# LayerNorm applies of the group loop: from VectorE subtract-multiply to ScalarE scale-and-bias

## The diff under test

In the group loop the six applies of a body, `(x - mean) * ry` on VectorE, become activations on ScalarE, `Identity(ry * x + shift)`, with `shift = -mean * ry` made by a tenth small step on VectorE. The finished x is applied at the end of step 3 as before, the context in step 4 (before: step 5), the next x in step 6 (before: step 7). ScalarE waits for the tenth step in step 3. A copy of one column is put ahead of two of the three applies. The applies ahead of the first group, and those of the last group's finished x, stay on VectorE.

```diff
--- before.py
+++ after.py
@@ -33,7 +33,7 @@
 NU = 8
 NFF = FF // P
 EPS = 1e-5
-LN_STEPS = 9
+LN_STEPS = 10
 POW_STEP = 5
 WO_T = H * DH // P
 
@@ -178,6 +178,7 @@
         moments = sb("moments", [P, 6, 2])
         var = sb("var", [P, 6])
         minus_half = sb("minus_half", [P, 6])
+        shift = sb("shift", [P, 6])
         rt = sb("rt", [P, 6])
         ry = sb("ry", [P, 6])
 
@@ -825,6 +826,17 @@
                     act.wait_ge(pv_filled, u)
                 act.activation(pT[0][:, :], t_ps[:, :], ACT.Copy).then_inc(pTh_done, 1)
 
+            def normalized(tiles, dst, col, done):
+
+                for i, t in enumerate(tiles):
+                    at = slice(col + i, col + i + 1)
+                    ins = act.activation(dst[:, i, :], t, ACT.Identity, bias=shift[:, at], scale=ry[:, at])
+                ins.then_inc(done, 1)
+
+            def x_tiles(g):
+
+                return [xs[:, bass.ds(g * 2 + i, 1), :].rearrange("p a n -> p (a n)") for i in range(2)]
+
             def hidden_high(s, g, first, last):
 
                 u = g * NU + s
@@ -873,6 +885,18 @@
                         split_hi(HI_SLOT[s])
                     if s < NU and not (first and s == 0):
                         hidden_tanh(s, g, first, last)
+                    if s == 3:
+                        act.wait_ge(ln_step, ln_base(g + 1) + LN_STEPS)
+                    if s in (3, 6) and not first:
+                        act.activation(gates_in[:, 1:2], gates[:, 1:2], ACT.Copy)
+                    if s == 3 and not first:
+                        normalized(x_tiles(g - 1), xn[:, 0:2, :], 4, x1norm_done)
+                    if s == 4 and not last:
+                        normalized([ct[:, i, :] for i in range(2)], xn[:, 2:4, :], 0, cnorm_done)
+                    if s == 6 and not last:
+                        if not first:
+                            act.wait_ge(row_copied, g + 1)
+                        normalized(x_tiles(g + 1), xn[:, 0:2, :], 2, xnorm_done)
                     if s in PARK_STEPS and not first and not last:
 
                         k = PARK_STEPS.index(s)
@@ -1037,13 +1061,15 @@
                     done = dve.tensor_tensor(rt[:, c], ry[:, c], ry[:, c], ALU.mult)
                 elif k == 7:
                     done = dve.scalar_tensor_tensor(rt[:, c], rt[:, c], -0.5, var[:, c], ALU.mult, ALU.mult)
+                elif k == 8:
+                    done = dve.scalar_tensor_tensor(ry[:, c], rt[:, c], 1.5, ry[:, c], ALU.add, ALU.mult)
                 else:
-                    done = dve.scalar_tensor_tensor(ry[:, c], rt[:, c], 1.5, ry[:, c], ALU.add, ALU.mult)
+                    done = dve.scalar_tensor_tensor(shift[:, c], moments[:, c, 0], -1.0, ry[:, c], ALU.mult, ALU.mult)
                 done.then_inc(ln_step, 1)
 
             def norm_apply(call, tiles, dst, col, done):
 
-                dve.wait_ge(ln_step, ln_base(call) + LN_STEPS)
+                dve.wait_ge(ln_step, ln_base(call) + LN_STEPS - 1)
                 for i, t in enumerate(tiles):
                     last = dve.tensor_scalar(dst[:, i, :], t, moments[:, col + i, 0:1], ry[:, col + i:col + i + 1],
                                              ALU.subtract, ALU.mult)
@@ -1136,10 +1162,11 @@
             dve.wait_ge(cols_filled, 1)
             dve.tensor_copy(cols[:, :, :], bank[0][:, 0:KT * NROW].rearrange("p (k n) -> p k n", k=KT)
                             ).then_inc(cols_done, 1)
-            for k in range(POW_STEP + 1, LN_STEPS):
+            for k in range(POW_STEP + 1, LN_STEPS - 1):
                 norm_step(0, k, 0, 4, 0, 0, None, None)
             norm_apply(0, x_tiles(0), xn[:, 0:2, :], 2, xnorm_done)
             norm_apply(0, [ct[:, i, :] for i in range(2)], xn[:, 2:4, :], 0, cnorm_done)
+            norm_step(0, LN_STEPS - 1, 0, 4, 0, 0, None, None)
             dve.wait_ge(cols_done, 1)
 
             def first_lo(dst, count, ready):
@@ -1218,10 +1245,6 @@
                         if not last:
                             dve.wait_ge(ctx_loaded, g * 16 + 32)
                         small_steps(2)
-                    if s == 7 and not last:
-                        if not first:
-                            dve.wait_ge(row_copied, g + 1)
-                        norm_apply(call, x_tiles(g + 1), xn[:, 0:2, :], 2, xnorm_done)
                     if s == 7 and not first:
                         choice_inverse(g - 1)
                     if s == 1:
@@ -1242,8 +1265,6 @@
                         attended_lo(u - 2)
                     if s == 3:
                         small_steps(1)
-                    if s == 5 and not last:
-                        norm_apply(call, [ct[:, i, :] for i in range(2)], xn[:, 2:4, :], 0, cnorm_done)
                     if s == 6 and not first:
                         take_logits(g - 1, mix_ps[mix_bank("GL", g, first, last)]).then_inc(mix_freed, 1)
                         dve.wait_ge(mix_freed, mix_index("GL", g, first, last) + 1)
@@ -1285,10 +1306,7 @@
                     if s == 2:
                         queries_lo(3, g, first, last, g)
                     if s == 3:
-                        small_steps(1)
-                    if s == 3 and not first:
-
-                        norm_apply(call, x_tiles(g - 1), xn[:, 0:2, :], 4, x1norm_done)
+                        small_steps(2)
                     if s == NU - 1 and not last:
                         transposed("TXx", g, first, last, g + 1)
                     if s == NU and not last:
```

## The program it belongs to

```python
x = x + tanh(g_xattn) * xattn(layernorm(x), ctx)     # 16 heads of 64, one shared k and v, and a SiLU feed-forward
x = x + tanh(g_ffn)   * ffn(layernorm(x))            # 8 experts, top 2, and a shared expert

def layernorm(x):
    m = mean(x, -1); v = var(x, -1)
    return (x - m) / sqrt(v + eps)
def xattn(x, ctx):
    xn, cn = layernorm(x) * ln_g + ln_b, layernorm(ctx) * cln_g + cln_b
    attn = softmax((xn @ Wq) @ k.T / 8)              # k, v = cn @ Wkv
    h, gate = split(xn @ Wff1)
    return (attn @ v) @ Wo + (silu(gate) * h) @ Wff2
def ffn(x):
    w, e = top2(softmax(x @ gate_w.T))
    return sum over the two experts of w * (silu(x @ up_w[e] + up_b[e]) @ down_w[e] + down_b[e]) + shared(x)
```

## The kernel as it stood

| | before |
|---|---|
| median of 3 runs | 525.65 us (522.88 to 527.71) |
| profiled execution, its own time | 525.86 us |
| its span | 523.8 us |
| busy PE / PEld | 494.2 (94%) / 480.6 (92%) |
| busy DVE / ACT / POOL | 387.3 (74%) / 327.5 (63%) / 304.7 (58%) |
| chain that ended last | PE 62%, DMA 11%, DVE 11%, issue 6%, POOL 4%, ACT 3% |
| granted clock, mean | 0.986 |

### Its profile

The page is one execution under the profiler, slowest core; times in us unless marked ns, Lnnn a source line. Parts: engine busy times, 40 slices in busy tenths (PEclk is TensorE's granted clock), DMA queues, the critical chain, the costliest instruction groups (busy, mean ns, idle before and its releaser), DMA issues.

```text
span 523.8 us, 13807 instructions
## 1 busy us (share of the span) xinstructions
PE 494.2 (94%) x3998; PEld 480.6 (92%) x3998; DVE 387.3 (74%) x1184; ACT 327.5 (63%) x1093; POOL 304.7 (58%) x349
## 2 busy tenths in 40 slices
PE   6989999999999999999999999999999989999970
PEld 5889999999999999999999999999997879999970
DVE  6667777788777778867887777687667698888860
ACT  2867656756665767576566656675676716767750
POOL 6688637445643855274456437553784444688883
PEclk9989999999999999999999999999999999999995
DMA  7920200021003000300210030004298985778863
GB/s 227 302 88 12 91 13 23 32 83 61 21 20 120 32 31 5 126 25 28 84 58 21 20 120 33 11 16 156 92 345 283 412 307 144 135 135 143 146 74 40
DMA packets 40470, 53.86 MB, mean 103 GB/s; under 512 B 4598, under 2 KB 34219, under 8 KB 39403
## 3 DMA queue, kind: packets, MB, share of 16 engines
q1 hardware_dynamic: 32400, 41.49, 24.1%
q0 software_dynamic: 8000, 11.86, 11.4%
q10 hardware_dynamic: 26, 0.01, 0.0%
HBM read 28.15 MB, written 25.21 MB: 102 GB/s over the span
## 4 chain that ended last, share of the span: by engine, by line
PE 62%; DMA 11%; DVE 11%; issue 6%; POOL 4%; ACT 3%; POOLq 1%; ACTq 0%; DVEq 0%
PE bank L1610 12%; PE bank L1611 11%; PE bank L1612 11%; DMA out_x<-norm_probs,th 9%; PE bank L1693 5%; PE bank L1705 4%; PE bank L1798 4%; PE bank L1788 4%; PE bank L1709 3%; PE bank L1696 3%; PE bank L1803 2%; DVE norm_probs L1048 2%; PE bank L1625 2%; DMA slot_rows<-spare,routing 1%; DVE nmax L1211 1%
## 5 line engine op out<-in xcount | busy, mean ns | idle before, releaser
L652 POOL TENSOR_TENSOR norm_probs<-norm_probs,rden 128x512 f32<-128x512 f32 x64 | 66.7, 1043 | 99.4 <-DVE rden L1261 99.0
L1610 PE MATMUL bank<-acts,weights 128*128 128x256 f32 x384 | 109.5, 285 | 0.0
L1611 PE MATMUL bank<-acts,weights 128*128 128x256 f32 x384 | 108.2, 282 | 0.0
L1612 PE MATMUL bank<-acts,weights 128*128 128x256 f32 x384 | 107.8, 281 | 0.0
L863 ACT ACTIVATE norm_probs<-bank,nmax 128x128 f32<-128x128 f32 x256 | 90.6, 370 | 15.9 <-DVE nmax L1211 15.4
L661 POOL TENSOR_TENSOR acts<-uf,acts 128x256 fp32r<-128x256 f32 x64 | 48.4, 757 | 56.5 <-ACT acts L834 56.4
L776 POOL DMA_INDIRECT out_x<-norm_probs,th x39 | 60.7, 1557 | 22.0 <-DMA out_x<-norm_probs,th 12.3
L1610 PEld LDWEIGHTS bank<-acts,weights 128*128 128x128 f32 x384 | 72.8, 190 | 0.1
L1612 PEld LDWEIGHTS bank<-acts,weights 128*128 128x128 f32 x384 | 72.7, 189 | 0.0
L1611 PEld LDWEIGHTS bank<-acts,weights 128*128 128x128 f32 x384 | 72.5, 189 | 0.0
L834 ACT ACTIVATE acts<-uf 128x256 fp32r<-128x256 f32 x64 | 26.8, 418 | 60.9 <-DVE uf L1201 60.7
(11 more groups left out here) (253 smaller groups left out, 1534.6 us busy)
## 6 DMA issues: line engine op xcount, KB each, us to landing
parked<-stage SPq DMA_DIRECT2D x12, 512.0 KB, 3.5
weights<-parked SPq DMA_DIRECT2D x6, 1024.0 KB, 9.9
slot_rows<-tf SPq DMA_DIRECT2D x8, 680.0 KB, 6.8
spare<-slot_rows SPq DMA_DIRECT2D x39, 136.0 KB, 3.3
xs<-in_x SPq DMA_DIRECT2D x8, 256.0 KB, 3.4
ct<-in_ctx SPq DMA_DIRECT2D x8, 256.0 KB, 2.7
stage<-in_L_ffn_up_w SPq DMA_DIRECT2D x8, 256.0 KB, 2.7
stage<-in_L_ffn_down_w SPq DMA_DIRECT2D x8, 256.0 KB, 3.0
```

The costliest lines, as they stand in the source:

```text
L652: pool.tensor_tensor(pr[:, s % 2], pr[:, s % 2], rden[:, s % 2, :].unsqueeze(2).broadcast_to((P, 4, P)), ALU.mult).then_inc(probs_ready, 1)
L1610: pe.matmul(ps, wts[1], mov[0], start=first, stop=False, skip_group_check=True)
L1611: pe.matmul(ps, wts[0], mov[0], start=False, stop=False, skip_group_check=True)
L1612: return pe.matmul(ps, wts[0], mov[1], start=False, stop=last, skip_group_check=True)
```

## On the chip

Slower: a run takes 0.64% more time than it did.

The changed kernel takes 528.64 us (median of 16 runs, 526.51 to 533.33) against 525.71 us (16 runs, 522.88 to 528.78). The ratio is 1.0064, 95% interval [1.0035, 1.0094]: slower by 1.8 to 4.9 us.

What follows compares the result with a forecast made beforehand. The prediction took TensorE to bound the kernel in the group bodies. Its terms summed as 525.65 - 2.1 + 0.7 + 0.2 = 524.4 us, range 520.5 to 528.5.

Steps and rivals of the forecast that it cites:

- next x to ScalarE in step 6: the wait in step 7 goes: Ahead of the projection in step 7: TensorE's wait, 2.1 us in six places over the kernel, should vanish, -2.1 us.
- finished x to ScalarE in step 3: Step 3: ScalarE waits for statistics, applies end near 137.9, TensorE loads at 137.97; break-even, 0.1 us allowed in seven groups, +0.7.
- context to ScalarE in step 4: Step 4: no cost term of its own; ScalarE's idle time was set against all three pairs of applies.
- last group's own statistics: Last group: its statistics get one more step of about 0.2 us, +0.2 us.
- TensorE bounds a body, so busy time taken off VectorE is worth nothing by itself: Group bodies: TensorE busy 43.62 of 44.00 us, so the end does not see six applies of some 0.41 us leaving VectorE.
- ScalarE has some 16 us idle per body for three pairs of 0.8 us.: Each group body: ScalarE's idle time, some 16 us, was set against three moved pairs of applies of 0.8 us.
- The rival named for the slower side: Step 3, seven bodies: blocked ScalarE queue makes TensorE wait 1 us each, about 532 us; over 1% slower, chance 0.12.
- the high part of the hidden tile: Behind ScalarE's wait in step 3: comes 1 us later than 136.65, still ahead of TensorE's use at 138.86.

## Looking back

### Why the prediction missed

Forecast were 524.4 us, within 1%, with the upper end of the range at 528.5. Measured were 528.64 against 525.71 us, ratio 1.0064 [1.0035, 1.0094]: slower, still within 1%, just above the range, and on the other side of the kernel before.

The terms of the forecast, against what TensorE's own marks (its weight loads for the transposes of the finished x, the context and the next x) give over the six loop bodies and the last group:

| term | forecast | measured |
|---|---|---|
| next x to ScalarE in step 6: the wait in step 7 goes | -2.1 us | -3.9 us |
| finished x to ScalarE in step 3 | +0.7 us | +2.3 us |
| context to ScalarE in step 4 | nothing | +4.0 us |
| last group's own statistics | +0.2 us | not seen |
| sum | -1.2 us | +2.4 us |

**The main cause** is the place that the two applies of the context were given in ScalarE's queue. They take 1.11 us there, in step 4 of every loop body, ahead of the high part of the transposed finished x, on which VectorE's low part, TensorE's logits in step 5 and, through VectorE's delay, TensorE's transposes in step 6 wait. They cost TensorE 0.69 us in the body shown, 9.14 against 8.45 us from the finished x's transposes to the context's, and 4.0 us over the six. With only their order changed, so that they come behind that high part, the body (from the transposes of one next x to those of the following one) fell from 48.28 to 47.59 us and the ratio to the kernel before from 1.0064 to 0.9996 [0.9976, 1.0017]. With these applies alone on ScalarE, and the others on VectorE, the kernel took 532.88 against 526.25 us, ratio 1.0138 [1.0106, 1.0170].

**Right: TensorE bounds a body, so busy time taken off VectorE is worth nothing by itself.** TensorE was busy 43.62 of 44 us in the middle of the loop before, and 43.72 after. VectorE lost 14.3 us of busy time, and the kernel is slower.

**Right in kind, too small in size: the wait ahead of the projection in step 7.** The forecast took 2.1 us off for it. It is gone in every run that has the next x on ScalarE, but TensorE's time from the context's transposes in step 6 to the next x's in step 7 fell by 0.66 us in a body, from 10.23 to 9.57, which adds up to 3.9 us. The 2.1 was read from the row of the matmul (0.38 us idle in a body). The weight load of the same product shows 0.58, nearer to the stall, and the distance between two marks on the same engine is surer than both. With the next x alone on ScalarE the kernel took 524.89 against 527.04 us, ratio 0.9969 [0.9942, 0.9996].

**Mis-sized: the finished x in step 3.** The forecast called it break-even, with 0.1 us a group. TensorE's time up to its transposes grew by 0.37 us in the body shown and by 2.3 us over seven groups; 0.24 of the 0.37 is a wait shown at those transposes. The start came as forecast, 0.24 us behind the end of the inverse root (forecast 0.3). The pair of applies was forecast at some 0.7 us, from a ScalarE copy of as many elements (0.42 us, and the next one 0.3 us behind it). It took 1.09: the two applies took 0.60 and 0.59 us. The pair ends at 136.52, TensorE's load of the tile comes at 136.63. Such a copy has no operand that is read per partition, the apply has two, scale and bias. The Trainium skill, "ScalarE: Activation LUTs", section "What ACT_TABLE_LOAD costs", gives 186 ns plus 0.833 ns an element, plus some 93 ns for each such pointer operand; an estimate from that page is 585 ns for 256 elements. The traces agree to within a tenth: 585 to 639 ns for the applies of x and 620 to 633 for those of the context. The same applies on VectorE took 0.41 us each where nothing collided, so the move also made the work half as long again.

**Failed: "ScalarE has some 16 us idle per body for three pairs of 0.8 us."** With this sentence the context's applies were put at nothing. They cost 4.0 us, and this is the step that gave the wrong sign: with that term the forecast's own sum would have lain 2.8 us above the kernel before. The idle time was real (ScalarE was busy 28.18 of 44 us), but it lies in pieces behind waits, and an engine that runs its queue in order gives it to an instruction only at that instruction's place. The forecast followed two of the three pairs, and the one that it dismissed with an average was the one that cost. It looked for what the moved work waits for, and not for what stands behind the moved work in the new queue: the high part of the transposed finished x had started 2.65 us behind TensorE's transposes, and starts 3.87 us behind them.

**The rival named for the slower side was not the mechanism.** It blamed ScalarE's standstill for the statistics in step 3, with about 532 us. The standstill is there, 1.54 us in the body shown, where ScalarE had idled 1.27 us before. But the high part of the hidden tile behind it, at 136.43, was still ahead of its use, as forecast. With the context's applies moved behind the high part of the finished x, and the standstill kept, the two waits at the logits and in step 6 were gone. With the context's applies alone on ScalarE, and no work of the finished x there, both were present.

**Not foreseen: the bias step** (the tenth small step, which makes `shift`). With the next x alone moved, 0.2 us a body were lost ahead of the finished x's transposes, since the step of 0.17 us brought the applies behind it, which stayed on VectorE, 0.1 us closer to GpSimd's pass: 1.23 us for the pair instead of 0.73. It was the same, 1.22 us, with the finished x put back on VectorE and the other two pairs on ScalarE; that kernel took 530.12 against 527.04 us, ratio 1.0077 [1.0039, 1.0115]. With the next x alone moved and the step put behind the applies, the step took 0.70 us itself, and the kernel was no faster (0.9981 [0.9957, 1.0004]).

**What stays open.** In all seven changed kernels the time lies above what TensorE's marks give over the six bodies and the last group. Against the kernel before, in us:

| what was changed | by the marks | by the ratio of the times |
|---|---|---|
| all three pairs on ScalarE (the change) | +2.4 | +3.4 (1.8 to 4.9) |
| the same, context applies behind the high part | -1.6 | -0.2 (-1.3 to 0.9) |
| the same, finished x back on VectorE | +2.5 | +4.1 (2.1 to 6.1) |
| the same, context back on VectorE | -1.6 | -0.2 (-1.3 to 0.9) |
| next x alone on ScalarE | -2.7 | -1.6 (-3.1 to -0.2) |
| next x alone, bias step behind the finished x | -2.5 | -1.0 (-2.3 to 0.2) |
| context alone on ScalarE | +6.1 | +7.3 (5.6 to 8.9) |

The marks are those of one execution of each kernel, and the rows lean on three sets of runs of the kernel before. The order and the distances agree, but there is 1.0 to 1.6 us more by the times in every row. In the traces the span behind the finished x's transposes in the last group is 146.2 us in the kernel before and 147.1 to 148.3 in the seven others. What costs this, in the parts ahead of and behind the loop, is not shown. The last group's own statistics are not it: from the finished x's transposes to that group's own logits (377.58 to 411.62 us before, 377.90 to 411.68 after) TensorE took 34.04 us before and 33.78 after. Within the wait at the finished x, the shares of the longer applies, of the small copy ahead of them and of the bias step were not tried apart.

### What to carry to other kernels

Before work is moved to an engine with idle time, list what stands behind its new place in that engine's queue, and how long each of those has until someone waits for it; an average of idle time says nothing of that. Price a moved operation by its operands as well as by its elements, from a row of the same form. Where TensorE is over 99% busy, measure a body by the distance of two of its own marks: here these settled what the times left uncertain, which spread over 3 to 7 us for one kernel.

### What the runs showed of the hardware

Applies on VectorE and passes of GpSimd that fall together hold each other up by much of an instruction. In the kernel before, the pair of applies took 0.73 us when it started 0.42 us ahead of GpSimd's pass, and that pass then took 0.91 instead of 0.74:

```profile
136.73 0.73 DVE L1048 TENSOR_SCALAR norm_probs<-xs,moments,ry 128x256 f32 x2
```

```profile
137.15 0.91 POOL L661 TENSOR_TENSOR acts<-uf,acts 128x256 fp32r<-128x256 f32 x1 [1.20 <-ACT acts L834]
```

With the next x alone on ScalarE it started 0.34 us ahead of the pass and took 1.23, and the pass 0.74: less than 0.1 us decided which of the two was held up. In step 7, beside two passes of 0.74 and 1.34 us, the pair took 2.04. Small operations are hit as well. A step of 128x6 elements took 0.70 instead of 0.17 us, and in the changed kernel, once the applies had left step 7, one of 128x2 took 1.30 us beside a pass of 1.29:

```profile
153.79 1.29 POOL L630 TENSOR_TENSOR acts<-tf,acts 128x512 fp32r<-128x512 f32 x1
...
153.81 1.30 DVE L1382 TENSOR_SCALAR routing<-routing,gates 128x2 f32<-128x2 f32 x1
```

The maxima, which VectorE reads from PSUM, kept to 0.68 to 0.69 us in all of the bodies shown. The Trainium skill, "SBUF — State Buffer", section "SBUF: two separate sides", has GpSimd and those VectorE operations that are in a two-port mode or have two inputs in SBUF share a port pair, as an exclusive lock held for the whole instruction. The traces agree: with the next x alone moved, the second apply ended at 136.38, 0.15 us behind the pass.

TensorE's clock differs in the tail between executions of near identical activity. Two kernels, before and after, in the same stretch, windows of 4 us (us, busy PE, PEld, DVE, ACT, POOL with counts, granted clock, DMA share, GB/s). Before:

```profile
428.00:432.00 4.00, 2.27 (x17) 1.72 (x16) 3.58 (x16) 0.73 (x2) 0.80 (x1) 1.00 0.81 272
432.00:436.00 4.00, 4.00 (x32) 3.56 (x32) 3.25 (x16) 2.54 (x7) 0.75 (x1) 1.00 0.77 233
```

After:

```profile
428.00:432.00 4.00, 2.33 (x17) 1.73 (x16) 3.58 (x16) 0.77 (x2) 0.80 (x1) 1.00 0.89 283
432.00:436.00 4.00, 4.00 (x22) 4.00 (x22) 2.23 (x6) 1.42 (x5) 0.75 (x1) 0.57 0.70 213
```

TensorE was busy 2.3 of 4 us in the window ahead in both, and only in the second was it then granted 0.57 of full speed on average, close to the lower of its two levels (1.2 of 2.4 GHz); the 4 us held 22 matmuls instead of 32. Of the eight kernels profiled, three show such a dip there, and the one slowest of all does not. From the finished x's transposes in the last group to its end the span is 146.2 us before and 147.5 after, so a difference of 1 us between single executions says little of a change.
